# A rebuilt beginning: x loaded first, the low parts of the FFN weights checked by matmuls, the first FFN behind the check

## The chip, the cores and the metric

The kernel runs on one core of one Trainium2 chip. The metric is the device time of one execution in microseconds; the median of a few runs is given, and the profile is that of one execution. A core has TensorE (PE, matmuls; PEld its weight loads), VectorE (DVE), ScalarE (ACT), GpSimd (POOL) and SyncE (SP), which here issues every transfer. They run side by side and wait for one another on semaphores.

## What is computed

A transformer layer on x of shape (8, 512, 512), attention and FFN in parallel on the same normalised input:

```
xn  = (x - mean(x)) / sqrt(var(x) + 1e-5)
q, k, v = split(xn @ Wqkv.T)          # 16 heads of 32, rotary embedding on q and k
att = softmax(q k.T / sqrt(32) + causal mask) v
g   = (xn @ gate_w.T) * gate_s        # gate_w, up_w: (1408, 512), entries -1, 0, 1
u   = (xn @ up_w.T) * up_s
ffn = ((silu(g) * u) @ down_w.T) * down_s
out = x + att @ WO.T + ffn
```

All inputs are float32.

## The kernel before, in words

Products of float32 precision are made from float16 halves. Each operand a is split into a high part (the float16 of a) and a low part (what is left), and a product is three matmuls: high x high, low x high, high x low (`TERMS`). The FFN weights are small integers, whose low part is zero; where that is so the third matmul can be left out. The kernel finds this out at run time: it reads a flag, and a branch on TensorE (`pe.If(... lo_flag ...)`) goes on with either all of `TERMS` or the first two. All matmuls of `gate`, `up` and `down` ahead of the word `known` in TensorE's order use three.

Work goes by batches of x (eight of 512 rows, each four tiles of 128 rows). For a batch b the steps are:

- `x_stats:b.t` (VectorE), `rstd` (GpSimd), `normalise` (ScalarE), `turn_x` (TensorE transposes a tile), `x_hi` (ScalarE) and `x_lo` (VectorE): xn, transposed, in halves.
- `project_qk:b.g.which` and `project_v:b.t` (TensorE). q and k go by four groups g of four heads: `rope_cos`, `rope_swap` (VectorE), `rope_sin`, `rope_add` (GpSimd), `qk_hi` (ScalarE), `qk_lo` (GpSimd). v: `v_hi` (ScalarE), `v_lo` (VectorE).
- attention of a group in three rounds r: `scores` (TensorE), `max` (VectorE), then `split_max`, `turn_max`, `max_t`, `scores_t` (TensorE, the same scores transposed), `exp`, `p_hi` (ScalarE), `p_lo` (VectorE), `values` (TensorE, attention times v and the row sums), `norm` (VectorE), `a_hi`, `a_lo`.
- FFN: eleven chunks c of `gate` and `up` (TensorE, banks `ps_f[0]` and `ps_f[1]`), `tanh` (ScalarE), `times_gate`, `times_up` (VectorE), `h_hi` (ScalarE), `h_lo` (GpSimd); then for each tile t `down0` and `down1`, `down_scale`, `out`, `add_x`, `add_out`, and the store.

The order of the steps on each engine is written out by hand in strings: `FIRST_PE`, `FIRST_DVE`, `FIRST_ACT`, `FIRST_POOL`, `FIRST_SP` for the first batch, and `BATCH_*` for each later one (an index of -1 is the batch before, 1 the next). Every engine takes its steps strictly in that order, and a step waits on the semaphores of its operands.

The weights arrive as float32 in 26 pieces (`q0`, `k0`, `v0`, `v1`, `p1` to `p3` for the other groups of q and k, `g0` to `g10` with a chunk of gate and up each, `d0` to `d5`, `o0`, `o1`), all loaded by SP at the beginning in the order `LOADS`. They are split in place: the halves of one piece are written over words of the piece before. So `w_hi:n` (ScalarE, line 811) waits for `w_lo` of the piece before (VectorE, line 638), and `w_lo:n` for `w_hi:n`; only `d5` has a place of its own. Both stand among the other steps in the engines' orders.

The flag is made by `w_max` (VectorE, one reduction over the low part of each of the 17 FFN pieces), `max_of_all`, `gather` (GpSimd, `partition_all_reduce`, line 952) and `flag`.

## Time and profile before

| what | before |
|---|---|
| median of 3 runs | 1237.49 us (1235.34 to 1237.67) |
| the profiled execution | 1236.96 us, of which its span 1235.2 us |
| TensorE busy in the span | 1169.1 us, 95% |
| VectorE busy | 853.3 us, 69% |
| ScalarE busy | 577.1 us, 47% |
| GpSimd busy | 554.7 us, 45% |
| mean granted TensorE clock | 0.986 |

A busy time is the sum over an engine's instructions with overlaps counted once; a matmul's own duration (some 379 ns for 512 columns) is longer than the step from one to the next, since they are pipelined, so what a matmul costs in a stream is read from start to start. The span begins with the first instruction and ends with the last; the time of an execution has 1.8 us more around it.

### The profile page before, as it was taken

The numbers are of one execution on the slowest core, as the hardware profiler recorded it, in microseconds if no ns is written. First come the engines' busy times: TensorE is split into PE (matmuls) and PEld (weight loads), VectorE is DVE, ScalarE is ACT, GpSimd is POOL, SyncE is SP. The second block draws the span as 40 slices with busy tenths as digits, with TensorE's granted clock in tenths as the row PEclk, the third lists the DMA queues.
The fourth block names the chain that finished last, engine by engine and source line by source line (L and its number), as shares of the span: only waits on it lengthen the run. The fifth ranks groups of instructions, "written<-read, shape, count | busy, mean of one in ns | idle before, by whom it ended". The sixth has DMA issues, their size and how long they took to land.

```text
span 1235.2 us, 28989 instructions
## 1 busy us (share of the span) xinstructions
PE 1169.1 (95%) x12718; PEld 576.1 (47%) x12718; DVE 853.3 (69%) x1217; ACT 577.1 (47%) x619; POOL 554.7 (45%) x456
## 2 busy tenths in 40 slices
...
GB/s 365 120 2 1 2 35 28 10 44 1 36 19 27 27 1 40 14 53 2 19 36 18 35 2 36 18 36 19 10 35 14 48 2 19 19 19 35 2 1 69
DMA packets 18273, 40.72 MB, mean 33 GB/s; under 512 B 2272, under 2 KB 2272, under 8 KB 18144
## 3 DMA queue, kind: packets, MB, share of 16 engines
...
## 4 chain that ended last, share of the span: by engine, by line
PE 75%; POOL 9%; issue 6%; DVE 3%; ACT 2%; SPq 2%; DMA 2%; POOLq 0%; ACTq 0%; DVEq 0%
PE ps_f L541 12%; PE ps_f L553 11%; PE ps_a L423 10%; PE ps_f L570 7%; PE ps_f L587 7%; PE ps_a L440 6%; PE ps_s L458 5%; PE ps_s L486 4%; PE ps_a L515 4%; POOL x_sin L920 3%; PE ps_s L463 3%; PE ps_s L497 2%; PE ps_a L522 2%; POOL x_cos L925 2%; DMA x_in<-x_dram 2%
## 5 line engine op out<-in xcount | busy, mean ns | idle before, releaser
L727 DVE TENSOR_TENSOR probs<-probs,p_hi 128x2048 f16<-128x2048 f32 (+1 forms) x96 | 195.6, 2046 | 76.7 <-ACT p_hi L855 76.0
L714 DVE TENSOR_REDUCE top<-ps_s 128x4 f32<-128x2048 f32 (+3 forms) x128 | 187.6, 1486 | 38.0 <-PE ps_s L463 37.0
L850 ACT ACTIVATE probs<-ps_s,smalls 128x2048 f32<-128x2048 f32 (+1 forms) x96 | 161.3, 1680 | 101.3 <-PE ps_s L497 101.3
L920 POOL TENSOR_TENSOR x_sin<-x_sin,rope_s 128x512 f32<-128x512 f32 x64 | 120.1, 1877 | 184.7 <-DVE x_sin L704 184.7
L942 POOL TENSOR_TENSOR hT<-inner,hT 128x512 f16<-128x512 f32 x88 | 131.4, 1493 | 130.1 <-ACT hT L875 128.8
L423 PE MATMUL ps_a<-xT,w_all 128*128 128x512 f16 x768 | 177.1, 382 | 2.4 <-DVE xT L687 1.4
L541 PE MATMUL ps_f<-xT,w_all 128*128 128x512 f16 x748 | 176.1, 379 | 0.4 <-DVE inner L744 0.4
L553 PE MATMUL ps_f<-xT,w_all 128*128 128x512 f16 x748 | 175.9, 379 | 0.1
L855 ACT ACTIVATE p_hi<-probs 128x2048 f16<-128x2048 f32 (+1 forms) x96 | 156.0, 1625 | 2.2
L570 PE MATMUL ps_f<-w_all,hT 128*128 128x512 f16 x660 | 151.7, 379 | 0.5 <-POOL hT L942 0.5
L423 PEld LDWEIGHTS ps_a<-xT,w_all 128*128 128x128 f16 x768 | 73.6, 99 | 83.7 <-issue 3.8
L440 PE MATMUL ps_a<-w_all,xT 128*128 128x512 f16 x384 | 90.1, 393 | 22.5 <-DVE w_all L638 22.5
L930 POOL TENSOR_TENSOR qkT<-x_cos,qkT 128x512 f16<-128x512 f32 x64 | 98.2, 1545 | 29.4 <-ACT qkT L839 22.7
L937 POOL TENSOR_TENSOR aT<-spread,aT 128x512 f16<-128x512 f32 x32 | 37.0, 1158 | 164.8 <-ACT aT L861 164.8
L553 PEld LDWEIGHTS ps_f<-xT,w_all 128*128 128x128 f16 x748 | 71.5, 98 | 82.9 <-DVE inner L750 0.3
L541 PEld LDWEIGHTS ps_f<-xT,w_all 128*128 128x128 f16 x748 | 69.2, 98 | 74.8 <-DVE inner L744 3.4
L861 ACT ACTIVATE aT<-spread 128x512 f16<-128x512 f32 x32 | 20.1, 630 | 164.7 <-PE ps_f L587 114.8
L570 PEld LDWEIGHTS ps_f<-w_all,hT 128*128 128x128 f16 x660 | 61.9, 98 | 70.9 <-POOL hT L942 2.1
L868 ACT ACTIVATE inner<-ps_f,smalls 128x512 f32<-128x512 f32 x88 | 60.0, 681 | 69.4 <-PE ps_f L541 68.0
L587 PE MATMUL ps_f<-w_all,aT 128*128 128x512 f16 x384 | 86.5, 379 | 0.0
L925 POOL TENSOR_TENSOR x_cos<-x_cos,x_sin 128x512 f32<-128x512 f32 x64 | 83.9, 1310 | 4.5
L697 DVE TENSOR_TENSOR x_cos<-ps_a,rope_s 128x512 f32<-128x512 f32 x64 | 44.2, 690 | 59.5 <-PE ps_a L423 59.5
...
## 6 DMA issues: line engine op xcount, KB each, us to landing
...
```

The costliest lines, as they stand in the source:

```text
L423: last = nc.tensor.matmul(ps_a[which][:, :], mine, xT[:, xp, k, :], start=(k == 0 and (xp, wp) == TERMS[0]), stop=(k == KT - 1 and (xp, wp ...
L440: last = nc.tensor.matmul(ps_a[t % 2][:, :], xT[:, xp, k, t * P:(t + 1) * P], weight(f"v{k // 2}", wp)[:, k % 2 * DIM:(k % 2 + 1) * DIM], ...
L541: last = nc.tensor.matmul(ps_f[0][:, :], weight(f"g{c}", wp)[:, k * P:(k + 1) * P], xT[:, xp, k, :], start=(k == 0 and (xp, wp) == inner_t ...
L553: last = nc.tensor.matmul(ps_f[1][:, :], weight(f"g{c}", wp)[:, (KT + k) * P:(KT + k + 1) * P], xT[:, xp, k, :], start=(k == 0 and (xp, wp ...
L570: last = nc.tensor.matmul(ps_f[t % 2][:, :], hT[:, t, hp, c, :], weight(f"d{c // 2}", wp)[:, c % 2 * DIM:(c % 2 + 1) * DIM], start=(c == 0 ...
L587: last = nc.tensor.matmul(ps_f[t % 2][:, :], aT[:, ap, g, t * P:(t + 1) * P], weight(f"o{g // 2}", wp)[:, g % 2 * DIM:(g % 2 + 1) * DIM], ...
L714: last = nc.vector.tensor_reduce(top[:, i, :], ps_s[:, :, at:at + (i + 1) * P], AX.X, ALU.max)
L727: nc.vector.tensor_tensor(p_lo_s[r], probs[r][:, :, :], p_hi_s[r][:, :, :], ALU.subtract).then_inc(p_lo, 1)
L850: nc.scalar.activation(probs[r][:, :, :], ps_s[:, :, 0:T_WIDTH[r]], ACT.Exp, bias=p_shift[:, :], scale=SCORE).then_inc(exp_done, 1)
L855: nc.scalar.activation(p_hi_s[r][:, :, :], probs[r][:, :, :], ACT.Copy).then_inc(p_hi, 1)
L920: nc.gpsimd.tensor_tensor(x_sin[:, :], x_sin[:, :], rope_s[:, 1, :], ALU.mult).then_inc(qk_sin, 1)
L942: nc.gpsimd.tensor_tensor(hT[:, :, LO, c, :], inner[:, c % 2, :].rearrange("p (t q) -> p t q", t=TILES), hT[:, :, HI, c, :], ALU.subtract) ...
```

## The change

- `LOADS`: the four tiles of x come ahead of `q0`; the scales come later, `d5` later.
- `rstd` works on two tiles at a time (four operations for a pair, where there were three for a tile), and `normalise` waits for a pair.
- ScalarE applies a Tanh to one column at the very beginning, which loads its function table.
- `w_max`, `max_of_all` and `gather` are removed. In their place `w_check:n` on TensorE multiplies the low part of each FFN piece by its own transpose, in blocks of 128 x 128, all added up in one region of `ps_f[0]`: its diagonal is a sum of squares. `lo_diag` (VectorE) takes the diagonal, `turn_flag` (TensorE) sums it over partitions with a matrix of -1, and `flag` (VectorE) makes the number that the branch reads.
- `known` moves in TensorE's order from the end of the first batch to behind `scores_t:0.1.2`. All `gate`, `up` and `down` now come after it; their waits for split weights are gone.
- The order strings are written anew, of the first batch and of the later ones. In the first batch the statistics of batch 1 (`x_stats:1.0`, `1.1`) no longer stand ahead of `w_lo:v0`. In later batches `values` 1 and 2 of the last group and its `norm` come behind the first `scores` of the next batch, `turn_x:1.2` and `1.3` ahead of `scores_t:0.3.0`, and both `project_qk:1.0` ahead of `scores_t:0.3.1`.

```diff
-LOADS = ("x0", "x1", "q0", "k0", "x2", "x3", "rope", "v0", "v1", "scales", "p1", "g0", "p2", "g1", "g2", "p3", "g3", "g4", "g5",
-         "g6", "g7", "d5", "g8", "g9", "g10", "d0", "d1", "d2", "d3", "d4", "o0", "o1")
+LOADS = ("x0", "x1", "x2", "x3", "q0", "k0", "rope", "v0", "v1", "p1", "g0", "p2", "g1", "g2", "p3", "scales", "g3", "g4", "g5",
+         "g6", "g7", "g8", "g9", "g10", "d5", "d0", "d1", "d2", "d3", "d4", "o0", "o1")
 FIRST_SP = """
-    load_x:1.0 load_x:1.1 load_x:1.2 load_x:1.3 load_x:2.0 load_x:2.1 load_res:0.0 load_row
+    load_x:1.0 load_x:1.1 load_row load_x:1.2 load_x:1.3 load_x:2.0 load_x:2.1 load_res:0.0 load_res:0.1
 FIRST_PE = """
...
+    turn_x:0.0 turn_x:0.1 turn_x:0.2 turn_x:0.3 project_qk:0.0.0 project_qk:0.0.1 project_v:0.0 w_check:g0
+    project_v:0.1 w_check:g1 project_v:0.2 w_check:g2 scores:0.0.0 project_v:0.3 w_check:d5 w_check:g3
+    project_qk:0.1.0 scores:0.0.1 w_check:g4 w_check:g5 scores:0.0.2 w_check:g6 turn_max:0.0 scores_t:0.0.0
+    w_check:g7 project_qk:0.1.1 scores_t:0.0.1 w_check:g8 w_check:g9 scores_t:0.0.2 values:0.0.0 w_check:g10
+    scores:0.1.0 w_check:d0 scores:0.1.1 w_check:d1 values:0.0.1 w_check:d2 scores:0.1.2 w_check:d3 turn_max:0.1
+    scores_t:0.1.0 w_check:d4 values:0.0.2 turn_flag scores_t:0.1.1 project_qk:0.2.0 scores_t:0.1.2 known
+    project_qk:0.2.1 gate:0.0 up:0.0 values:0.1.0 values:0.1.1 values:0.1.2 gate:0.1 up:0.1 scores:0.2.0 gate:0.2
...
+    scores:0.3.2 gate:0.10 up:0.10 turn_max:0.3 turn_x:1.2 turn_x:1.3 scores_t:0.3.0 down0:0.0 project_qk:1.0.0
+    project_qk:1.0.1 scores_t:0.3.1 down1:0.0 down0:0.1 scores_t:0.3.2 down1:0.1 values:0.3.0
 BATCH_PE = """
...
+    scores:0.0.0 values:-1.3.1 values:-1.3.2 down0:-1.2 scores:0.0.1 project_v:0.0 project_v:0.1 scores:0.0.2
...
 FIRST_DVE = """
-    x_stats:0.0 x_stats:0.1 w_lo:q0 x_lo:0.0 w_lo:k0 x_stats:0.2 x_stats:0.3 x_lo:0.1 x_lo:0.2 x_lo:0.3 x_stats:1.0
-    x_stats:1.1 w_lo:v0 rope_cos:0.0.0 rope_swap:0.0.0 scales rope_cos:0.0.1 w_lo:v1 rope_swap:0.0.1 w_lo:p1 w_lo:g0
...
+    x_stats:0.0 x_stats:0.1 x_stats:0.2 x_stats:0.3 w_lo:q0 w_lo:k0 x_lo:0.0 x_lo:0.1 w_lo:v0 x_lo:0.2 x_lo:0.3
+    w_lo:v1 w_lo:p1 rope_cos:0.0.0 rope_swap:0.0.0 w_lo:g0 rope_cos:0.0.1 scales w_lo:p2 rope_swap:0.0.1 v_lo:0.0
+    w_lo:g1 w_lo:g2 v_lo:0.1 w_lo:p3 v_lo:0.2 w_lo:d5 w_lo:g3 max:0.0.0 w_lo:g4 rope_cos:0.1.0 rope_swap:0.1.0
+    w_lo:g5 max:0.0.1 w_lo:g6 max:0.0.2 split_max:0.0 w_lo:g7 x_stats:1.0 v_lo:0.3 w_lo:g8 x_stats:1.1
+    rope_cos:0.1.1 rope_swap:0.1.1 w_lo:g9 p_lo:0.0.0 w_lo:g10 w_lo:d0 max:0.1.0 w_lo:d1 p_lo:0.0.1 w_lo:d2
+    max:0.1.1 w_lo:d3 max:0.1.2 split_max:0.1 w_lo:d4 p_lo:0.0.2 w_lo:o0 lo_diag norm:0.0 flag p_lo:0.1.0
+    rope_cos:0.2.0 rope_swap:0.2.0 w_lo:o1 p_lo:0.1.1 rope_cos:0.2.1 rope_swap:0.2.1 p_lo:0.1.2 times_gate:0.0
...
 BATCH_DVE = """
...
+    max:0.0.0 norm:-1.3 max:0.0.1 v_lo:0.0 v_lo:0.1 max:0.0.2 split_max:0.0 v_lo:0.2 v_lo:0.3 rope_cos:0.1.0
...
+            def w_check(name):
+                if name == "d5":
+                    pe.wait_ge(w_last_lo, 1)
+                else:
+                    pe.wait_ge(w_lo, NUMBER[name] + 1)
+
+                lo = weight(name, LO)
+                for k in range(dict(PIECES)[name] // P):
+                    last = nc.tensor.matmul(ps_f[0][:, 0:P], lo[:, k * P:(k + 1) * P], lo[:, k * P:(k + 1) * P],
+                                            start=(name == first_checked and k == 0), stop=False, skip_group_check=True)
+                last.then_inc(lo_checked, 1)
+
+            def turn_flag():
+                pe.wait_ge(lo_diagonal, 1)
+                nc.tensor.matmul(ps_f[1][0:HD, 0:P], minus[:, 0:HD], lo_squares, start=True, stop=True).then_inc(lo_turned, 1)
...
-                if b == 0:
-                    pe.wait_ge(w_lo, NUMBER[f"g{c}"] + 1)
...
-            def w_max(name):
...
-                nc.vector.tensor_reduce(lo_max[:, n:n + 1], weight(name, LO), AX.X, ALU.max,
-                                        apply_absolute_value=True).then_inc(lo_maxed, 1)
...
+            def lo_diag():
+                dve.wait_ge(lo_checked, len(INNER_PIECES))
+                nc.vector.tensor_tensor(lo_squares, ps_f[0][:, 0:P], ident[:, :], ALU.mult).then_inc(lo_diagonal, 1)
...
             def norm(a):
                 dve.wait_ge(valued, 3 * a + 3)
                 dve.wait_ge(aT_lo, a)
+                if a == 0:
+                    dve.wait_ge(lo_turned, 1)
...
+            nc.scalar.activation(lo_any[:, 0:1], p_shift[:, :], ACT.Tanh).then_inc(table_loaded, 1)
...
-            def rstd_of(b, t):
...
+            def rstd_of(b, u):
+                at, pair = 2 * b + u, slice(2 * u, 2 * u + 2)
...
-            def gather():
-                pool.wait_ge(lo_maxed, len(INNER_PIECES) + 2)
-                nc.gpsimd.partition_all_reduce(lo_any[:, 1:2], lo_any[:, 0:1], P,
-                                               bass.bass_isa.ReduceOp.max).then_inc(lo_gathered, 1)
```

## Rows read from the trace of the kernel before

**Rows 1.** The page, busy time, share of the span and instructions of each engine.

```profile
PE 1169.1 (95%) x12718; PEld 576.1 (47%) x12718; DVE 853.3 (69%) x1217; ACT 577.1 (47%) x619; POOL 554.7 (45%) x456
```

**Rows 2.** What TensorE waited for, whole span: us, times, longest.

```profile
PE ps_a L440 <- DVE w_all L638: 22.5, 1, 22.5
PE ps_s L458 <- POOL qkT L930: 11.8, 8, 5.8
```

**Rows 3.** What TensorE waited for between 222 and 1180 us.

```profile
PE ps_s L486 <- ACT mT L844: 6.0, 6, 1.0
PE ps_s L458 <- POOL qkT L930: 3.8, 6, 0.7
```

**Rows 4.** Busy time by stretch, one batch: PE, PEld, DVE, ACT, POOL; clock, DMA, GB/s.

```profile
222.00:365.00 143.00, 141.29 (x1576) 70.03 (x1575) 99.81 (x146) 68.75 (x74) 69.34 (x55) 1.00 0.08 24
```

**Rows 5.** VectorE in order of time: start, us, line, operation, idle before.

```profile
40.34 0.69 DVE L681 BATCH_NORM_STATS2 norms<-x_in 128x6 f32<-128x512 f32 x1 [21.97 <-DMA x_in<-x_dram]
...
76.45 2.22 DVE L638 SCALAR_TENSOR_TENSOR w_all<-w_all 128x1024 f16<-128x1024 f32 x1
...
91.91 0.95 DVE L733 RECIPROCAL spread<-ps_a 128x128 f32<-128x128 f32 x1
```

**Rows 6.** The chain that ended last, up to 60 us: start, us, what.

```profile
24.11 16.20 DMA x_in<-x_dram
```

**Rows 7.** GpSimd in order of time, around the reduction over partitions.

```profile
197.90 0.38 POOL L952 PARTITION_ALL_REDUCE lo_any<-lo_any  x1 [5.79 <-issue]
205.02 1.15 POOL L930 TENSOR_TENSOR qkT<-x_cos,qkT 128x512 f16<-128x512 f32 x1 [6.74 <-issue]
```

**Rows 8.** TensorE in order of time, from several stretches.

```profile
18.43 7.40 PE L423 MATMUL ps_a<-xT,w_all 128*128 128x512 f16 x24 [1.42 <-DVE xT L687]
...
63.11 0.62 PE L463 MATMUL ps_s<-mask,ident_b 128*128 128x128 bf16 x8
63.56 2.75 PE L440 MATMUL ps_a<-w_all,xT 128*128 128x512 f16 x12
...
211.25 1.47 PE L458 MATMUL ps_s<-qkT 32*128 32x512 f16 x12 [5.79 <-POOL qkT L930]
...
213.04 7.39 PE L440 MATMUL ps_a<-w_all,xT 128*128 128x512 f16 x24
...
329.33 1.89 PE L541 MATMUL ps_f<-xT,w_all 128*128 128x512 f16 x8
331.06 1.89 PE L553 MATMUL ps_f<-xT,w_all 128*128 128x512 f16 x8
...
1201.29 0.51 PE L486 MATMUL ps_s<-qkT 32*128 32x256 f16 x12 [2.06 <-ACT probs L850]
```

**Rows 9.** ScalarE in order of time, its first instruction.

```profile
5.70 1.28 ACT L816 ACT_TABLE_LOAD   x1 [5.70 <-POOL norms L915]
```

**Rows 10.** Groups of instructions by line: busy, mean ns of one | idle before.

```profile
L727 DVE TENSOR_TENSOR probs<-probs,p_hi 128x2048 f16<-128x2048 f32 x64 | 154.7, 2417 | 68.3 <-ACT p_hi L855 67.6
L714 DVE TENSOR_REDUCE top<-ps_s 128x4 f32<-128x2048 f32 (+3 forms) x128 | 187.6, 1486 | 38.0 <-PE ps_s L463 37.0
L704 DVE STREAM_SHUFFLE x_sin<-ps_a 128x512 f32<-128x512 f32 x64 | 46.9, 732 | 0.2
L638 DVE SCALAR_TENSOR_TENSOR w_all<-w_all 128x1024 f16<-128x1024 f32 x23 | 33.2, 1443 | 2.9 <-ACT w_all L811 2.9
L811 ACT ACTIVATE w_all<-w_all 128x1024 f16<-128x1024 f32 x23 | 24.2, 1051 | 11.9 <-DVE w_all L638 11.8
L647 DVE TENSOR_REDUCE smalls<-w_all 128x1 f32<-128x1024 f16 x16 | 19.2, 1208 | 0.0
L721 DVE TENSOR_TENSOR m<-top,m 128x16 bf16<-128x16 f32 x32 | 13.2, 411 | 1.1
```

**Rows 11.** Busy time by stretch, columns as in rows 4.

```profile
40.00:60.00 20.00, 11.64 (x54) 4.67 (x55) 14.95 (x21) 9.73 (x12) 10.99 (x12) 0.67 0.01 3
...
42.00:120.00 78.00, 70.95 (x698) 33.61 (x699) 70.05 (x83) 46.26 (x50) 36.70 (x28) 0.93 0.01 2
...
16.00:90.00 74.00, 49.60 (x380) 22.02 (x384) 43.77 (x51) 30.02 (x33) 23.80 (x19) 0.84 0.34 133
```

More of the change, by code:

```diff
@@ L3 @@
 import numpy as np
-import concourse.bass as bass
 from concourse import mybir
@@ L100 @@
-    project_qk:1.0.1 scores_t:0.3.2 down1:0.0 down0:0.1 values:0.3.0 values:0.3.1 values:0.3.2 down1:0.1
+    scores:0.0.0 values:-1.3.1 values:-1.3.2 down0:-1.2 scores:0.0.1 project_v:0.0 project_v:0.1 scores:0.0.2
+    project_v:0.2 project_v:0.3 turn_max:0.0 project_qk:0.1.0 scores_t:0.0.0 project_qk:0.1.1 scores_t:0.0.1
+    down1:-1.2 down0:-1.3 scores_t:0.0.2 down1:-1.3 scores:0.1.0 out:-1.0 out:-1.1 scores:0.1.1 out:-1.2
+    values:0.0.0 scores:0.1.2 values:0.0.1 values:0.0.2 out:-1.3 turn_max:0.1 gate:0.0 scores_t:0.1.0
@@ L101 @@
+    down0:0.0 project_qk:1.0.0 project_qk:1.0.1 scores_t:0.3.1 down1:0.0 down0:0.1 scores_t:0.3.2 down1:0.1
+    values:0.3.0
 """
 FIRST_DVE = """
-    x_stats:0.0 x_stats:0.1 w_lo:q0 x_lo:0.0 w_lo:k0 x_stats:0.2 x_stats:0.3 x_lo:0.1 x_lo:0.2 x_lo:0.3 x_stats:1.0
-    x_stats:1.1 w_lo:v0 rope_cos:0.0.0 rope_swap:0.0.0 scales rope_cos:0.0.1 w_lo:v1 rope_swap:0.0.1 w_lo:p1 w_lo:g0
-    v_lo:0.0 w_max:g0 w_lo:p2 v_lo:0.1 max:0.0.0 w_lo:g1 v_lo:0.2 max:0.0.1 w_lo:g2 v_lo:0.3 times_gate:0.0
-    rope_cos:0.1.0 max:0.0.2 split_max:0.0 rope_swap:0.1.0 w_lo:p3 times_gate:0.1 w_max:g2 rope_cos:0.1.1
@@ new lines @@
+    rope_cos:0.3.1 rope_swap:0.3.1 p_lo:0.2.0 times_gate:0.5 times_up:0.5 p_lo:0.2.1 p_lo:0.2.2 times_gate:0.6
+    times_up:0.6 norm:0.2 times_gate:0.7 times_up:0.7 max:0.3.0 times_gate:0.8 x_stats:1.2 times_up:0.8 x_stats:1.3
+    max:0.3.1 times_gate:0.9 times_up:0.9 max:0.3.2 split_max:0.3 times_gate:0.10 times_up:0.10 x_lo:1.0 x_lo:1.1
+    x_lo:1.2 x_lo:1.3 x_stats:2.0 x_stats:2.1 p_lo:0.3.0 rope_cos:1.0.0 rope_swap:1.0.0 rope_cos:1.0.1
+    rope_swap:1.0.1 down_scale:0.0 p_lo:0.3.1 down_scale:0.1 p_lo:0.3.2
```

203 lines of the change are left out of this document (88 added, 115 removed).

## The prediction

> **What bounds the kernel now.** I read the page first: TensorE is busy for 95% of the span, the next engine, VectorE, for 69% [rows 1]. So time can come off only where TensorE idles, where it runs at half clock, or where matmuls go. The list of what TensorE waited for gives the idle time: one wait of 22.5 us for a split weight and eight waits, 11.8 us in all, for the low part of q and k head the list [rows 2]. The same list over 222 to 1180 us holds some 10 us, 9.8 of it in two rows [rows 3], and a batch there fills 141.3 of 143.0 us [rows 4]. So nearly everything that a schedule can save lies ahead of 215 us, and there are two holes in it.
>
> The first: VectorE sits idle for 21.97 us until 40.34 us [rows 5], because `x_stats:1.0` stands ahead of `w_lo:v0` in its order. The tile was asked for at 24.11 us, behind every weight load of the same queue, and landed 16.20 us later [rows 6]. All engines that need v wait with it.
>
> The second: GpSimd's reduction over partitions, which makes the flag. It starts after 5.79 us of idle time, and the next `qk_lo` after 6.74 us more, although its data were ready [rows 7]. TensorE ran out of work and waited 5.79 us for that q and k before `scores` of batch 1 at 211.25 us; the 24 matmuls behind it took 7.39 us, where full clock makes 5.2 [rows 8].
>
> **The change, part by part.** I price it at TensorE's arrival at `scores` of batch 1, 211.25 us before.
>
> *Matmuls removed.* `gate` and `up` of batch 0 go from 12 to 8 products (22 steps, 88 matmuls), `down` of its first two tiles from 33 to 22 each (22 matmuls): 110 in all. Eight at full clock step in 1.73 us (329.33 to 331.06), 0.216 each [rows 8]: 23.8 us.
>
> *Matmuls added.* 132 products of 128 columns (16 pieces of eight, d5 with four), and one that turns the flag. Eight of this width step in 0.45 us (63.11 to 63.56 [rows 8]), 0.056 each: 7.4 us. They stand where TensorE will be waiting for pieces anyway, so they cost nothing there; without that cover, 7.4 us.
>
> *Start.* With x loaded first, all four tiles land some 1 us after the second does now. The table load (1.28 us, in front of the first normalise [rows 9]) moves into the wait for x, and the pair-wise rstd replaces twelve small GpSimd operations by eight. Normalising four tiles in a row, turning and splitting them brings the first projection to about 16 us from 18.43 [rows 8]; bounds 14 and 18.4.
>
> *When are the checked weights split?* Each piece is a strict alternation: ScalarE's high part (1.05), then VectorE's low part (1.44 mean, 1.2 alone, up to 2.2 in some rows [rows 5, 10]), then the next piece. For the 20 pieces from v1 to d4 that alone is 20 x 2.5 = 50 us. VectorE's own queue is longer, though the 17 reductions of low parts (1.21 each [rows 10]) are gone from it. From 16 us until `w_lo:d4` it holds 20 low parts (28.9), d5 (1.0), 14 operations of 512 columns (four v_lo, four rope_cos, four swaps, two x_stats with their aggregates; 14 x 0.7 = 9.8, plus 0.7 for aggregates and scales), the maxima of two groups with their splits (2 x (4 x 1.49 + 2 x 0.41) = 13.5) and two long p_lo (4.8): 58.7 us [rows 10]. Between 42 and 120 us, doing such a mix, VectorE was busy 70.05 of 78.00 us, 90% [rows 11]; 58.7/0.9 = 65, so d4 is split at 81 us. Bounds: no idle at all and every low part at 1.2, 16 + 54 = 70; every low part at 2.2 and the same idle, 98. I take 81, as the mean duration is measured in just this neighbourhood.
>
> *From there to the FFN.* Behind d4 on VectorE stand p_lo (1.3), w_lo:o0 (1.4), the diagonal product (below 0.7), then norm:0.0 (a reciprocal of 0.95 [rows 5], four small shuffles and a product, about 3.1 with their hand-overs) ahead of the flag's three tiny operations. `project_qk:0.2.0` waits for that norm: TensorE is let go at about 87 us, does it (2.6) and a `scores_t` (0.9), and reads the flag at 90.5 us; VectorE has it at 88. So the flag itself costs nothing; the norm and the weights do. The branch was inside the 5.79 us wait before [rows 8], so it costs 0 to 5.8; I take 1.
>
> *Work behind the flag until `scores` of batch 1.* 22 gates and ups (39.2), five projections (13.2), four halves of down (9.9), attention of groups 2 and 3 with what is left of group 1, less two `values` moved into the next batch (21.3), four turns of x (1.8): 85.4 us, from the steps in [rows 8] and their neighbours. VectorE has some 67 us in that stretch, so TensorE sets it. On SP's queue `load_row` now stands ahead of `load_x:1.2` and waits for w_lo:o1, near 95 us; the load behind it can't start before `turn_x:1.0`, late in the batch, so it costs nothing. Waits: 3 us, between the 1.7 of a steady batch [rows 3, 4] and some 6 us in 120 to 200 us now. Half clock after the idle time ahead of it: the 24 matmuls at 18.43 took 7.40 us against 24 x 0.216 = 5.2 [rows 8], so 2 us.
>
> A rule speaks against the change here. The granted clock, over the stretch of 40 to 60 us that follows and ends the 22.5 us wait, was 0.67, a mean of half and full [rows 11]. The Trainium skill (TensorE: Matmul & The Clock Gate, "The HAM clock gate") says that half rate is the default and that only activity releases it. By that rule the sparse stretch ahead of the flag would run cold, which the second rival prices at 1219 us in place of 1200.
>
> Arrival: 90.5 + 1 + 85.4 + 3 + 2 = 181.9 us. Against 211.25 that is 29.3. Less 1.8 us for the two `values` that now come after it, plus 2.7 for the cold 24 matmuls (and first scores) behind the old 5.79 us wait [rows 8], which are not cold now: **30 us** saved.
>
> *Steady batches.* The orders are rewritten with the same products, so at best 10 us of waits vanish [rows 3]. `project_qk` of the next batch is earlier and its ropes no longer stand behind a p_lo; that should remove the wait of 0.7 for qkT, 3.8 in all. Against that, `turn_x:1.2` and `1.3` now precede `scores_t:0.3.0`; they fill the 1.0 us wait for mT, but need x_lo, and mT comes after one more ScalarE copy: I take no gain. `norm` of the last group is now behind `max:0.0.0`, and `project_v:0.0` behind it, with almost no slack: 0 to 2 us a batch. Sum: 3 us saved, bounds 10 saved and 14 lost (seven times 2). Tail: `scores_t` in the last batch waited 2.06 us for an exp [rows 8]; a `down` and both halves of the next now stand between, so 2 us saved.
>
> Sum: 30 + 3 + 2 = 35. The profiled execution took 1236.96 us (span 1235.2), the median of the runs is 0.5 above it: 1237 - 35 = 1202; my estimates of waits are on the careful side (walking the four queues from one piece to the next gives d4 at 78 us, not 81), so I say **1200 us**.
>
> **Rivals.**
> 1. *The new batch order saves more*: all 10 us of [rows 3] go, and d4 is split at 74. 1202 - 7 - 7 = 1188. For it: each wait in a steady batch has one releaser and at most 1.0 us. Against: the tight norm.
> 2. *The stretch ahead of the flag runs cold.* TensorE has 47 us of full-clock work between 16 and 88; all at half clock is 94, and the flag is read at 110 instead of 90.5: 1200 + 19 = 1219. Against it: between 16 and 90 us now, with 22.5 us of idle time in it, the mean clock was still 0.84 [rows 11].
> 3. *GpSimd slows every low part* to 2.2 us: d4 at 98, 1217. For it: the row at 76.45 us [rows 5]; against: the mean is 1.44 [rows 10].
> 4. *The norm gates each batch (ends slower).* If `project_v:0.0` waits for max, norm and their neighbours, the batch grows. From 5.3 us a batch over my forecast, in seven batches, the gain is gone (37/7); at 6 us it is 1200 + 42 = 1242. What stands ahead of that norm is one reduction of 2.3 us, so 2 us a batch are plausible (1214), 5 hardly.
> 5. *The change doesn't do what it says*: the flag reads as set, the three-product branch runs, 132 extra matmuls in each of eight batches instead of the 110 now: 946 x 0.216 = +204, about 1430. The checked sums are of exact zeros, so I hardly believe it.
> 6. *The branch stalls.* It has no 5.79 us wait to hide in any more [rows 8]; at all of that, 1205, inside the likeliest case's range. The Trainium skill (Runtime: NRT & Kernel Launch, "Instruction fetch mechanics") says that a taken branch out of the fetched instructions waits for their fetch; no row here shows it apart.
>
> **How the numbers follow.** Likeliest, rival 6 within it: 0.66 (1192 to 1209). Rival 1: 0.13. Rivals 2 and 3: 0.08 and 0.06. Rival 4: 0.05, of which 0.03 at 2 us a batch is still faster. Rival 5: 0.01. The rest, 0.01, small mishaps that add up to no change. The range takes in rival 1 and most of rivals 2 and 3: 1187 to 1216. This kernel's runs tell about 0.2% from no change: faster 0.96, same 0.01, slower 0.03 (0.02 of rival 4, and rival 5).
>
> **What would show it.** VectorE's idle time before 40 us gone and v0 split by 16; GpSimd without its reduction; `w_lo:d4` done near 81 us; TensorE's first FFN matmul near 93; 176 matmuls in `gate` and `up` of batch 0; `scores` of batch 1 near 182; in the batches after, qkT waits gone and perhaps a wait of `project_v` for the norm. Wrong would be: d4 after 95, a clock near half until 90, or a batch longer than 143 us.

## The result, and the profile after

| what | before | after |
|---|---|---|
| median | 1237.58 us (1235.34 to 1239.2, 4 runs) | 1227.07 us (1225.62 to 1227.82, 4 runs) |
| profiled execution, span | 1236.96, 1235.2 us | 1227.24, 1225.5 us |
| `scores` of batch 1 starts at | 211.25 us | 187.58 us |
| from one batch to the next, steady | 143.25 us | 145.63 us |
| from `scores` of batch 7 to the end | 161.56 us | 164.17 us |

The ratio is 0.9915, with an interval of 0.9897 to 0.9933. The kernel became 10.5 us faster, not 37: the direction was forecast, the size was not, and 1227 lies outside the stated range. The table holds the account. Batch 1 starts 23.7 us earlier. Its own period shrinks by 0.5 us (146.11 to 145.62), because before it held the half-clock matmuls. Then five periods lose 2.37 us each and the last stretch 2.6 us: 23.67 + 0.49 - 11.85 - 2.61 = 9.7 us, the difference of the two spans.

First the page of the changed kernel, its line of busy times, beside [rows 1]:

```profile
PE 1156.4 (94%) x12741; PEld 575.3 (47%) x12741; DVE 839.7 (69%) x1201; ACT 582.4 (48%) x620; POOL 579.1 (47%) x423
```

TensorE works 12.7 us less and the span is 9.7 us shorter, so the matmuls that went did take their time along, and idle time did not shrink on top of it. Where the idle time is now is in the list of what TensorE waited for, whole span (us in total, times, longest), beside [rows 2]:

```profile
PE ps_s L461 <- POOL qkT L946: 15.4, 16, 1.2
PE ps_a L406 <- DVE xT L698: 11.7, 8, 2.0
...
PE ps_a L426 <- issue: 5.9, 2, 3.4
```

The 22.5 us wait is gone and no single wait is longer than 3.4 us but the one for x at the very start (9.5 us). In its place stand many short ones, and one that names no producer: "issue" before a projection, twice. The same list over 196 to 1160 us, beside [rows 3]:

```profile
PE ps_s L461 <- POOL qkT L946: 13.9, 14, 1.2
PE ps_a L406 <- DVE xT L698: 8.3, 6, 1.4
PE ps_a L518 <- issue: 3.5, 7, 0.5
```

A batch waited 1.7 us in two places; it now waits 3.9 us in four: 1.4 for the low part of x ahead of `turn_x:1.2`, 1.2 for q and k at `scores:0.1.0`, 0.8 for them at the next batch's `scores:0.0.0`, and 0.5 at a `values`. The wait for mT is gone, as the new order meant it to be. The stretch of [rows 4] reads, with the columns given there:

```profile
222.00:365.00 143.00, 139.45 (x1567) 69.35 (x1568) 98.93 (x146) 67.38 (x72) 69.31 (x51) 1.00 0.08 24
```

TensorE is at full clock and has lost 1.84 us of work in the same 143 us. It is idle time, not slower matmuls.

Now the beginning, TensorE in order of time (start, us, line, operation, idle before), beside [rows 8]:

```profile
16.83 7.94 PE L426 MATMUL ps_a<-xT,w_all 128*128 128x512 f16 x24 [1.41 <-DVE xT L698]
...
87.07 0.22 PE L547 MATMUL ps_f<-spread,minus 128*32 128x128 bf16 x1
...
90.21 2.75 PE L426 MATMUL ps_a<-xT,w_all 128*128 128x512 f16 x12 [1.22 <-DVE spread L752]
...
93.44 0.40 PE L500 MATMUL ps_s<-ident_b,mask 128*128 128x128 bf16 x4
97.27 1.01 PE L426 MATMUL ps_a<-xT,w_all 128*128 128x512 f16 x2 [3.44 <-issue]
100.79 3.92 PE L426 MATMUL ps_a<-xT,w_all 128*128 128x512 f16 x10 [2.50 <-issue]
104.54 1.67 PE L558 MATMUL ps_f<-xT,w_all 128*128 128x512 f16 x7
```

The branch stands behind the row at 93.44, whose four matmuls are through at 93.67 (they step in 0.23). From there to the first `gate` at 104.54 are 10.9 us, for twelve matmuls that take 2.6 us at full clock. So the branch costs 8.3 us: 3.44 + 2.50 of idle time, cut by two matmuls in the middle, and some 2.3 us because those matmuls step at about twice their time. VectorE in the stretch ahead of it, beside [rows 5]:

```profile
81.40 1.22 DVE L657 SCALAR_TENSOR_TENSOR w_all<-w_all 128x1024 f16<-128x1024 f32 x1
...
86.21 0.29 DVE L662 TENSOR_TENSOR spread<-ps_f,ident 128x128 bf16<-128x128 f32 x1 [1.18 <-PE ps_f L541]
87.42 0.96 DVE L746 RECIPROCAL spread<-ps_a 128x128 f32<-128x128 f32 x1 [0.92 <-PE ps_f L547]
...
90.46 0.14 DVE L671 CAST lo_flag<-lo_any 32x1 int32<-32x1 f32 x1
```

`w_lo:d4` is the row at 81.40, the diagonal that at 86.21, the flag is ready at 90.6. And busy time by stretch, columns as in [rows 4] with the clock as the third number from the end, beside [rows 11]:

```profile
40.00:60.00 20.00, 15.82 (x182) 9.05 (x181) 16.40 (x23) 11.44 (x11) 6.09 (x7) 0.83 0.03 10
60.00:80.00 20.00, 11.64 (x237) 7.56 (x235) 18.11 (x12) 12.74 (x13) 6.72 (x3) 0.91 0.01 2
80.00:100.00 20.00, 12.05 (x143) 6.23 (x143) 16.15 (x26) 13.87 (x12) 5.50 (x3) 0.76 0.05 16
16.00:90.00 74.00, 55.78 (x633) 30.60 (x633) 59.59 (x72) 42.91 (x44) 23.10 (x16) 0.88 0.34 135
```

The stretch ahead of the flag is sparse but not cold: 0.88 on average, against 0.84 before.

Last, the two new waits of a batch. TensorE at both, late in batch 1 (`turn_x:1.2`) and in batch 2 (`scores:0.1.0`), and GpSimd and VectorE ahead of the later one:

```profile
312.43 1.23 PE L406 MATMUL ps_a<-ident,x_in 128*128 128x128 f32 x8 [1.39 <-DVE xT L698]
...
368.46 0.83 PE L461 MATMUL ps_s<-qkT 32*128 32x512 f16 x12 [1.17 <-POOL qkT L946]
```

```profile
355.54 1.27 POOL L936 TENSOR_TENSOR x_sin<-x_sin,rope_s 128x512 f32<-128x512 f32 x1 [14.42 <-DVE x_sin L715]
...
359.44 3.34 POOL L936 TENSOR_TENSOR x_sin<-x_sin,rope_s 128x512 f32<-128x512 f32 x1 [1.28 <-DVE x_sin L715]
362.86 1.27 POOL L941 TENSOR_TENSOR x_cos<-x_cos,x_sin 128x512 f32<-128x512 f32 x1
364.09 4.32 POOL L946 TENSOR_TENSOR qkT<-x_cos,qkT 128x512 f16<-128x512 f32 x2
```

```profile
359.36 2.29 DVE L738 TENSOR_TENSOR probs<-probs,p_hi 128x2048 f16<-128x2048 f32 x1
...
363.67 2.60 DVE L738 TENSOR_TENSOR probs<-probs,p_hi 128x2048 f16<-128x2048 f32 x1 [1.28 <-ACT p_hi L866]
```

GpSimd's last `qk_lo` ends at 368.41 and `scores:0.1.0` starts at 368.46. The GpSimd operations that lie beside a `p_lo` are long: 3.34 us for a `rope_sin`, where the one at 355.54 took 1.27, and 4.32 for two `qk_lo`, where a `qk_lo` alone took 1.15 us [rows 7].

### The profile page after: what moved, and what is told of

Its sections match the earlier page's. It is cut to its first block, busy times and chain, and to the rows that moved or that the text cites. A ratio compares the mean times of both kernels' runs of the same rounds, so it can differ in the third digit from the quotient of the medians.

```text
span 1225.5 us, 28955 instructions
## 1 busy us (share of the span) xinstructions
PE 1156.4 (94%) x12741; PEld 575.3 (47%) x12741; DVE 839.7 (69%) x1201; ACT 582.4 (48%) x620; POOL 579.1 (47%) x423
## 4 chain that ended last, share of the span: by engine, by line
PE 60%; issue 17%; POOL 16%; DVE 5%; ACT 1%; DMA 0%; SPq 0%; POOLq 0%; DVEq 0%; ACTq 0%
PE ps_f L570 10%; PE ps_f L558 9%; PE ps_a L426 8%; POOL x_sin L936 7%; PE ps_f L584 7%; PE ps_f L601 7%; PE ps_s L461 4%; POOL x_cos L941 3%; POOL qkT L946 3%; PE ps_a L518 3%; PE ps_s L489 3%; PE ps_s L466 3%; PE ps_a L525 2%; PE ps_s L500 2%; POOL aT L953 1%
## 5 line engine op out<-in xcount | busy, mean ns | idle before, releaser
L936 POOL TENSOR_TENSOR x_sin<-x_sin,rope_s 128x512 f32<-128x512 f32 x64 | 153.0, 2391 | 263.0 <-DVE x_sin L715 263.0
L738 DVE TENSOR_TENSOR probs<-probs,p_hi 128x2048 f16<-128x2048 f32 (+1 forms) x96 | 206.9, 2156 | 38.0 <-ACT p_hi L866 37.7
L558 PE MATMUL ps_f<-xT,w_all 128*128 128x512 f16 x704 | 166.5, 379 | 0.0
L570 PE MATMUL ps_f<-xT,w_all 128*128 128x512 f16 x704 | 166.4, 379 | 0.0
L958 POOL TENSOR_TENSOR hT<-inner,hT 128x512 f16<-128x512 f32 x88 | 103.5, 1176 | 121.0 <-ACT hT L886 120.9
L946 POOL TENSOR_TENSOR qkT<-x_cos,qkT 128x512 f16<-128x512 f32 x64 | 124.1, 1947 | 9.3 <-ACT qkT L850 8.8
L426 PEld LDWEIGHTS ps_a<-xT,w_all 128*128 128x128 f16 x768 | 74.4, 99 | 94.1 <-issue 14.5
L570 PEld LDWEIGHTS ps_f<-xT,w_all 128*128 128x128 f16 x704 | 66.9, 98 | 73.9
L558 PEld LDWEIGHTS ps_f<-xT,w_all 128*128 128x128 f16 x704 | 65.7, 98 | 69.4
L757 DVE SCALAR_TENSOR_TENSOR inner<-inner,ps_f 128x512 f32<-128x512 f32 x88 | 60.0, 682 | 45.2 <-ACT inner L879 43.2
L886 ACT ACTIVATE hT<-inner 128x512 f16<-128x512 f32 x88 | 55.0, 625 | 75.7 <-DVE inner L763 75.6
L855 ACT ACTIVATE mT<-ps_s 128x512 bf16<-128x512 bf16 x32 | 19.1, 596 | 148.8 <-PE ps_s L474 148.8
L461 PE MATMUL ps_s<-qkT 32*128 32x512 f16 (+3 forms) x1536 | 70.0, 299 | 20.4 <-POOL qkT L946 15.4
```

What stands on the lines that cost most here:

```text
L426: last = nc.tensor.matmul(ps_a[which][:, :], mine, xT[:, xp, k, :], start=(k == 0 and (xp, wp) == TERMS[0]), stop=(k == KT - 1 and (xp, wp ...
L461: nc.tensor.matmul(ps_s[:, h, at:at + width], qkT[rows, par, 0, qp, i * P:(i + 1) * P], qkT[rows, par, 1, kp, 0:width], start=(n == 0 and ...
L558: last = nc.tensor.matmul(ps_f[0][:, :], weight(f"g{c}", wp)[:, k * P:(k + 1) * P], xT[:, xp, k, :], start=(k == 0 and (xp, wp) == inner_t ...
L570: last = nc.tensor.matmul(ps_f[1][:, :], weight(f"g{c}", wp)[:, (KT + k) * P:(KT + k + 1) * P], xT[:, xp, k, :], start=(k == 0 and (xp, wp ...
L738: nc.vector.tensor_tensor(p_lo_s[r], probs[r][:, :, :], p_hi_s[r][:, :, :], ALU.subtract).then_inc(p_lo, 1)
L936: nc.gpsimd.tensor_tensor(x_sin[:, :], x_sin[:, :], rope_s[:, 1, :], ALU.mult).then_inc(qk_sin, 1)
```

## The experiments

"Period" below is the time from `scores` of one batch to that of the next, "start" that of batch 1; both are read from TensorE in order of time. Ratios are to the kernel before, run on the same chip in the same series.

### Which half of the change did what

**New beginning, old batches.** From the changed kernel, with all `BATCH_*` orders and the last part of the `FIRST_*` orders of before:

```diff
 BATCH_PE = """
-    scores:0.0.0 values:-1.3.1 values:-1.3.2 down0:-1.2 scores:0.0.1 project_v:0.0 project_v:0.1 scores:0.0.2
+    scores:0.0.0 project_v:0.0 project_v:0.1 scores:0.0.1 project_v:0.2 project_v:0.3 scores:0.0.2 project_qk:0.1.0
...
```

> The changed kernel with the orders of the later batches (and the tail of the first batch that fits them) as they were before; the start, the check by products and the branch stay. Theory A (the new batch orders lose 2.4 us in each batch and 2.6 us in the last): batch period back to 143.3 us from 145.6, time 1227 - 14 = 1213, range 1210 to 1216. Rival (the period follows from how the batches are entered, or from the pair-wise rstd, and not from the orders): period stays near 145.6, time 1225 to 1229.

Measured: 1238.98 us, ratio 1.0006 (0.9993 to 1.002); start 189.1, periods 146.3 to 147.9. Neither theory holds. The start kept its gain and the batches lost it all, to a wait that neither kernel has. What TensorE waited for between 200 and 1060 us:

```profile
PE ps_f L556 <- DVE inner L755: 17.2, 6, 3.0
PE ps_s L487 <- ACT mT L853: 6.0, 6, 1.0
PE ps_s L459 <- POOL qkT L944: 4.3, 5, 1.6
```

The hybrid keeps one thing of the change that it should not: the pair-wise `rstd`. In the old order `x_stats:1.3` stands behind `max:0.3.1`; ScalarE's `normalise:1.2` now waits for the pair, so for that too, and `tanh:0.9` stands behind it, and the `gate` whose bank it frees behind that. So this run says nothing about the old orders as such; the next two do.

**Old batches, statistics one step earlier.** The same, with `x_stats` of the second pair moved ahead:

```diff
-    p_lo:0.2.2 norm:0.2 times_gate:0.7 times_up:0.7 max:0.3.0 times_gate:0.8 x_stats:1.2 times_up:0.8 max:0.3.1
-    x_stats:1.3 times_gate:0.9 times_up:0.9 max:0.3.2 split_max:0.3 times_gate:0.10 times_up:0.10 x_lo:1.0 x_lo:1.1
+    p_lo:0.2.2 norm:0.2 times_gate:0.7 times_up:0.7 max:0.3.0 x_stats:1.2 times_gate:0.8 x_stats:1.3 times_up:0.8
+    max:0.3.1 times_gate:0.9 times_up:0.9 max:0.3.2 split_max:0.3 times_gate:0.10 times_up:0.10 x_lo:1.0 x_lo:1.1
```

> As the run with the new start and the old batch orders (whose gates waited 2.9 us a batch, because ScalarE stood in front of normalise:1.2 until the pair's second statistics, behind max:0.3.1, were done), but with x_stats:1.2 and 1.3 of a later batch on VectorE where the changed kernel has them, ahead of times_up:0.8. Theory A: the gates' wait of 2.9 us goes, the period comes to 143.3 to 143.8 us, time 1212 to 1217. Rival (the old orders can't keep their period with pair-wise rstd, as the statistics now delay times_gate or the maxima): 145 to 147 us a batch, 1224 to 1236.

Measured: 1234.07 us, ratio 0.9967 (0.9953 to 0.9981), periods 145.5 to 148.8. The wait for `inner` became 13.5 us in place of 17.2, no more: the pair's `rstd` also stands behind `h_lo:0.8` on GpSimd. The rival holds: with pairs, the old orders can't keep their period by this move.

**Old batches, `rstd` by the tile.** The changed kernel's beginning, with the old orders and the old `rstd` together:

```diff
-            def rstd_of(b, u):
-                at, pair = 2 * b + u, slice(2 * u, 2 * u + 2)
+            def rstd_of(b, t):
...
-                act.wait_ge(rstd_done, 4 * (2 * b + t // 2 + 1))
+                act.wait_ge(rstd_done, 3 * (b * TILES + t + 1))
```

> The changed kernel's start (x first, the check by products, the branch behind scores_t:0.1.2), with the later batches wholly as before: their orders, and rstd and normalise tile by tile again. Theory A': the period of 143.3 us belongs to the old orders together with tile-wise rstd, so the batches come back to 143.3 us and the time to 1227 - 14 = 1213 (1210 to 1216). Rival (the start itself leaves the later batches slower, through where they are entered): 1224 to 1230.

Measured: 1213.07 us, ratio 0.9796 (0.9778 to 0.9815), start 189.6, period 143.25. TensorE's waits between 200 and 1060 us are in the two places of [rows 3], with 1.0 us each time for mT and 0.7 for q and k but for one of 1.4, in the one batch that took 143.96 us:

```profile
PE ps_s L487 <- ACT mT L853: 6.0, 6, 1.0
PE ps_s L459 <- POOL qkT L941: 4.8, 6, 1.4
```

So the new batches, orders and `rstd` together, cost 14 us against the old ones: 1227.07 - 1213.07, although this kernel starts batch 1 two microseconds later. That is the largest term of the miss.

**Old beginning, new batches.** From before, with the orders of the later batches and of the seam from the change, `rstd` still by the tile:

```diff
 BATCH_PE = """
-    scores:0.0.0 project_v:0.0 project_v:0.1 scores:0.0.1 project_v:0.2 project_v:0.3 scores:0.0.2 project_qk:0.1.0
+    scores:0.0.0 values:-1.3.1 values:-1.3.2 down0:-1.2 scores:0.0.1 project_v:0.0 project_v:0.1 scores:0.0.2
...
```

> The kernel before with only the orders of the later batches (and the tail of the first) of the changed kernel; rstd tile by tile, the flag by the reduction over partitions, the branch at the end of the first batch. Theory A: a batch takes 145.6 us, time 1237.5 + 14 = 1252, range 1247 to 1256. Rival (period not from the orders): 1235 to 1240.

Measured: 1258.03 us, ratio 1.0157 (1.0128 to 1.0187), period 145.63. The same period with either `rstd`: it belongs to the orders. The rest of the 20 us is at the seam, where the wait behind GpSimd's reduction grew from 5.79 [rows 8] to 9.5 us, since the new order puts less work ahead of it.

### What in the new order costs 2.4 us a batch

**`turn_x:1.2` and `1.3` back behind `scores_t:0.3.0`**, on TensorE, and `max_t:0.3` ahead on ScalarE:

```diff
-    scores:0.3.1 gate:0.9 up:0.9 scores:0.3.2 gate:0.10 up:0.10 turn_max:0.3 turn_x:1.2 turn_x:1.3 scores_t:0.3.0
+    up:0.9 scores:0.3.2 gate:0.10 up:0.10 turn_max:0.3 scores_t:0.3.0 turn_x:1.2 turn_x:1.3 down0:0.0 project_qk:1.0.0
```

> The changed kernel with one piece of the batch order undone: turn_x:1.2 and 1.3 behind scores_t:0.3.0 on TensorE, and max_t:0.3 directly behind x_hi:1.0 on ScalarE. Theory A1 (the wait of 1.4 us of turn_x for x_lo takes the place of the old wait of 1.0 us for mT, and costs 0.5 us a batch): period 145.1, time 1223 to 1225. Rival (the wait only moves): 1226 to 1228.

Measured: 1227.11 us, ratio 0.9918 (0.9896 to 0.9941), no change against the kernel after. The wait for x (1.4) went, the one for mT (1.0) came back, and q and k took more. In the profiled execution four of the six periods are 145.4 to 145.7 us, about what they were, and two are 147.5 and 147.0; its start is 184.9. That earlier start isn't the edit's doing: the projection ahead of the branch begins there at 87.86 us in place of 90.21, and what stands ahead of it is the same in both kernels.

**`values:0.0.0` back ahead of `scores:0.1.0`:**

```diff
-    down1:-1.2 down0:-1.3 scores_t:0.0.2 down1:-1.3 scores:0.1.0 out:-1.0 out:-1.1 scores:0.1.1 out:-1.2
-    values:0.0.0 scores:0.1.2 values:0.0.1 values:0.0.2 out:-1.3 turn_max:0.1 gate:0.0 scores_t:0.1.0
+    down1:-1.2 down0:-1.3 scores_t:0.0.2 values:0.0.0 down1:-1.3 scores:0.1.0 out:-1.0 out:-1.1 scores:0.1.1 out:-1.2
+    scores:0.1.2 values:0.0.1 values:0.0.2 out:-1.3 turn_max:0.1 gate:0.0 scores_t:0.1.0 project_qk:0.2.0
```

> The changed kernel with one other piece undone: values:0.0.0 ahead of scores:0.1.0 in the later batches. Theory A2 (the wait of 1.2 us of scores:0.1.0 for the low part of k comes from 5 us less work in front of it; values:0.0.0 gives 1.2 us back): the wait goes, period 144.4 to 144.7, time 1219 to 1222. Rival (values:0.0.0 then waits for its p_lo instead): 1226 to 1229.

Measured: 1219.8 us, ratio 0.9851 (0.983 to 0.9872), period 144.50. Its waits over 200 to 1060 us:

```profile
PE ps_a L405 <- DVE xT L697: 8.3, 6, 1.4
PE ps_s L460 <- POOL qkT L945: 4.8, 6, 0.8
PE ps_a L517 <- issue: 3.1, 6, 0.5
```

The 1.2 us wait at `scores:0.1.0` is gone and 1.13 us a batch with it. Between `project_qk:0.1.1` and the `scores` that needs it there were some 14.5 us of matmuls in the old order, from the first of these rows to the second, and 9.4 in the new, from the third to the wait that ends at 368.46:

```profile
376.29 0.83 PE L486 MATMUL ps_s<-qkT 32*128 32x512 f16 x12
...
390.82 0.82 PE L458 MATMUL ps_s<-qkT 32*128 32x512 f16 x12
```

```profile
357.90 0.67 PE L489 MATMUL ps_s<-qkT 32*128 32x384 f16 x12
```

The chain of rope and split behind that projection took 9.7 us in the old order (376.40 to 386.07) and takes 10.4 in the new: VectorE takes the projection up at 358.00 and the last `qk_lo` ends at 368.41. So the new order leaves 1 us too little. The one `values` moved back makes it 10.6 us, just enough.

**The last `values` and `norm` back in their own batch too:**

```diff
-    scores:0.0.0 values:-1.3.1 values:-1.3.2 down0:-1.2 scores:0.0.1 project_v:0.0 project_v:0.1 scores:0.0.2
+    scores:0.0.0 down0:-1.2 scores:0.0.1 project_v:0.0 project_v:0.1 scores:0.0.2 project_v:0.2 project_v:0.3
```

> As o3 (values:0.0.0 ahead of scores:0.1.0), and values 1 and 2 of the last group and its norm again at the end of their own batch. Theory A3 (the split of these values over the next scores costs the 0.5 us wait without a releaser, and the norm behind max:0.0.0 pushes VectorE's queue): period 143.5 to 144.0 from 144.5, time 1214 to 1217. Rival (the rest comes from turn_x and the mT copy, and the 3 us of work now ahead of the norm only move): 144.4 to 145, 1219 to 1223.

Measured: 1226.07 us, ratio 0.9906 (0.9883 to 0.993), period 145.63: 1.13 us a batch worse than the run above. `scores:0.0.1` now waits for the maximum ahead of it, since less work lies between:

```profile
PE ps_s L460 <- DVE top L724: 6.3, 5, 1.3
```

So putting these `values` and the `norm` into the next batch, the step in which I had seen the danger, is a gain in this order. The old order ends a batch with them and has no such wait, so it holds for this order only. The other 1.25 us a batch are not pinned on one piece: the waits name 1.4 for x against 1.0 for mT, 0.5 of "issue" that before did not have, and 0.1 more for q and k, 1.0 in sum, and what goes with them wasn't tried.

### What the branch costs

**No branch.** Two products at once behind `known`:

```diff
-            with pe.If(pe.value_load(lo_flag[0:1, 0:1], min_val=0, max_val=1) > 0):
-                run(order[known:], TERMS)
-            with pe.Else():
-                run(order[known:], TERMS[:2])
+            run(order[known:], TERMS[:2])
```

> The changed kernel, but TensorE waits for the flag and goes on with two products without reading it: no register load and no branch. The path with three FFN products is left out. Theory B (the branch costs the 5.9 us of idle time without a releaser in front of and inside project_qk:0.2.1, and about 2 us of half clock behind it): 1227 - 8 = 1219, range 1217 to 1221. Rival (that idle time is something else, such as the queue's own fetch of instructions at this place, which would stay): 1225 to 1228.

Measured: 1220.61 us, ratio 0.9862 (0.9834 to 0.9891), start 180.25, 7.3 us earlier. Nothing idles between the projection and the `gate`:

```profile
92.84 2.75 PE L426 MATMUL ps_a<-xT,w_all 128*128 128x512 f16 x12
95.43 1.89 PE L558 MATMUL ps_f<-xT,w_all 128*128 128x512 f16 x8
```

**The two products right behind the test.** The same branch, turned round, so that the path taken here is the one next in memory:

```diff
-            with pe.If(pe.value_load(lo_flag[0:1, 0:1], min_val=0, max_val=1) > 0):
-                run(order[known:], TERMS)
-            with pe.Else():
-                run(order[known:], TERMS[:2])
+            with pe.If(pe.value_load(lo_flag[0:1, 0:1], min_val=0, max_val=1) < 1):
+                run(order[known:], TERMS[:2])
+            with pe.Else():
+                run(order[known:], TERMS)
```

> The changed kernel with the branch turned round: the path with two products stands directly behind the test, the one with three behind it. Theory B3 (what costs is the jump over the three-product code to instructions that are not fetched): the idle time without a releaser falls from 5.9 us to 1 to 3, time 1222 to 1224. Rival B4 (reading the flag into a register and testing it costs the time, wherever the code lies): 1226 to 1228.

Measured: 1220.09 us, ratio 0.9858 (0.9839 to 0.9877), start 180.28: as fast as without any branch. The same place:

```profile
89.34 2.75 PE L426 MATMUL ps_a<-xT,w_all 128*128 128x512 f16 x12 [0.85 <-DVE spread L752]
...
93.18 2.75 PE L426 MATMUL ps_a<-xT,w_all 128*128 128x512 f16 x12 [0.21 <-issue]
```

Waiting for the flag, loading it and testing it cost 0.21 us. What cost 7 us was the jump over the three-product code. No run varied its length. The Trainium skill (Runtime: NRT & Kernel Launch, "Instruction fetch mechanics") says that a taken branch to code that isn't fetched yet must wait for its fetch, and that fetching ahead is purely sequential; the pair of kernels agrees, with 5.94 us of idle time on the far path and 0.21 on the near one.

**The branch one projection later:**

```diff
-    scores_t:0.1.0 w_check:d4 values:0.0.2 turn_flag scores_t:0.1.1 project_qk:0.2.0 scores_t:0.1.2 known
-    project_qk:0.2.1 gate:0.0 up:0.0 values:0.1.0 values:0.1.1 values:0.1.2 gate:0.1 up:0.1 scores:0.2.0 gate:0.2
+    w_check:d4 values:0.0.2 turn_flag scores_t:0.1.1 project_qk:0.2.0 scores_t:0.1.2 project_qk:0.2.1 known gate:0.0
+    up:0.0 values:0.1.0 values:0.1.1 values:0.1.2 gate:0.1 up:0.1 scores:0.2.0 gate:0.2 up:0.2 scores:0.2.1 gate:0.3
```

> The changed kernel with the branch one step later, behind project_qk:0.2.1 (12 matmuls, 2.6 us). Theory B1 (the stall begins when the flag is there, at about 90.6 us, so that queued matmuls cover it): time falls by 2 to 3 us, 1224 to 1225, and the idle time without a releaser from 5.9 to about 3.3. Theory B2 (the stall begins only when TensorE has run empty): 1226 to 1228, the idle time unchanged behind project_qk:0.2.1.

Measured: 1224.61 us, ratio 0.9889 (0.9861 to 0.9917), start 184.94, 2.6 us earlier:

```profile
97.46 0.61 PE L558 MATMUL ps_f<-xT,w_all 128*128 128x512 f16 x2 [1.31 <-issue]
100.97 2.72 PE L558 MATMUL ps_f<-xT,w_all 128*128 128x512 f16 x6 [2.91 <-issue]
```

The idle time fell from 5.94 to 4.2 us although the branch is the same. It reads as if the sequencer takes the branch once the flag is there, while the matmuls handed over earlier run on; what stands ahead of the branch then covers that much of the stall. This isn't shown: in six other kernels with the branch at its place the idle time was 5.6 to 6.6 us, but in the one with a single check, below, it was 3.99 with nothing more queued ahead. So moving code can shorten a stall as well.

### The holes of the beginning, one at a time

**Only the statistics moved.** From before, with `x_stats:1.0` and `1.1` behind `w_lo:p3` (and their `rstd` and `normalise` later), nothing else:

```diff
 FIRST_DVE = """
-    x_stats:0.0 x_stats:0.1 w_lo:q0 x_lo:0.0 w_lo:k0 x_stats:0.2 x_stats:0.3 x_lo:0.1 x_lo:0.2 x_lo:0.3 x_stats:1.0
-    x_stats:1.1 w_lo:v0 rope_cos:0.0.0 rope_swap:0.0.0 scales rope_cos:0.0.1 w_lo:v1 rope_swap:0.0.1 w_lo:p1 w_lo:g0
...
```

> The kernel before with one edit: statistics, rstd and normalise of the first two tiles of batch 1 stand behind w_lo:p3 (VectorE), qk_lo:0.1.0 (GpSimd) and qk_hi:0.1.1 (ScalarE), so that v0 is split at once. The 22.5 us wait goes in both theories. Theory C (the time lies in TensorE's work, so nearly all of it stays won): 1237.5 - 20 = 1217, range 1214 to 1222. Rival (VectorE's queue of splits, reductions and maxima then sets the pace until 120 us, and half or more is given back): 1225 to 1232.

Measured: 1225.28 us, ratio 0.9891 (0.9869 to 0.9913), start 201.2, period 143.24. A 22.5 us hole closed and 12.8 us were kept; TensorE then waited 6.1 us for `probs` and up to 6.5 for q and k. This single move of before gains as much as the whole change: it starts batch 1 some 13.6 us later, and its later batches, left alone, win that back.

**No reduction over partitions.** From before; the flag is read from partition 0 alone:

```diff
-                dve.wait_ge(lo_gathered, 1)
-                nc.vector.tensor_copy(lo_flag[:, :], lo_any[:, 1:2]).then_inc(lo_known, 1)
+                dve.wait_ge(lo_maxed, len(INNER_PIECES) + 2)
+                nc.vector.tensor_copy(lo_flag[:, :], lo_any[:, 0:1]).then_inc(lo_known, 1)
```

> The kernel before without the reduction over partitions on GpSimd; the flag is taken from the maximum of one partition, so what is left out is the check of the other 127. Theory E (GpSimd's 13 us stop is what made TensorE wait 5.79 us ahead of scores of batch 1 and run at half clock behind it): that wait below 1 us, scores of batch 1 at 205 to 206 us, time 1237.5 - 8.5 = 1229. Rival (the wait is that of the branch and the late project_qk, the reduction is hidden): 1235 to 1238.

Measured: 1236.04 us, ratio 0.9987 (0.9975 to 0.9998). GpSimd's 12.5 us of stops are gone, q and k are ready 10 us sooner, and TensorE idles at the same `scores` for another reason:

```profile
204.58 0.37 PE L457 MATMUL ps_s<-qkT 32*128 32x512 f16 x1 [1.34 <-issue]
207.91 0.82 PE L457 MATMUL ps_s<-qkT 32*128 32x512 f16 x11 [2.96 <-issue]
```

The 5.79 us wait [rows 8] and the 4.3 us, which I take for the branch's stall, lay on top of one another. Taking the wait away alone gives only the difference, 1.5 us, and the medians differ by 2.0 (the profiled execution, 1232.32 us, is the shortest of the ten).

**One check in place of seventeen.** From the changed kernel, with `w_check:d4` alone:

```diff
-                dve.wait_ge(lo_checked, len(INNER_PIECES))
+                dve.wait_ge(lo_checked, 1)
```

> The changed kernel with w_check for d4 alone; the check of the other 16 pieces (124 products) is left out. Theory D (the checks lie in TensorE's waits for pieces, VectorE's queue sets when d4 is split): d4 still split at 81 to 83 us, time 1225 to 1228. Rival (the 7 us of products delay scores and values and through them VectorE): 1219 to 1223.

Measured: 1223.84 us, ratio 0.9883 (0.9864 to 0.9902), start 184.22, 3.4 us earlier. Between the two expectations, but the trace puts most of it elsewhere than in the checks:

```profile
89.62 2.75 PE L424 MATMUL ps_a<-xT,w_all 128*128 128x512 f16 x12 [1.22 <-DVE spread L750]
...
97.24 4.11 PE L424 MATMUL ps_a<-xT,w_all 128*128 128x512 f16 x12 [3.99 <-issue]
101.19 1.89 PE L556 MATMUL ps_f<-xT,w_all 128*128 128x512 f16 x8
```

The projection ahead of the branch begins at 89.62 in place of 90.21. That says nothing of the other 124 checking matmuls: kernels with all of them and an edit only behind this place begin it between 87.86 and 90.04 (89.34 with the branch turned round), so no cost of theirs can be told. The other 2.75 us are the stall: one of 3.99 us in place of 3.44 + 2.50, and less half clock behind it. Why the stall came in one piece here isn't shown; the program is 124 matmuls shorter ahead of the branch, and every address behind it moved.

### The best of both

The new beginning, the old batches with `rstd` by the tile, the branch turned round and one projection later:

```diff
-            with pe.If(pe.value_load(lo_flag[0:1, 0:1], min_val=0, max_val=1) > 0):
-                run(order[known:], TERMS)
+            with pe.If(pe.value_load(lo_flag[0:1, 0:1], min_val=0, max_val=1) < 1):
+                run(order[known:], TERMS[:2])
...
-                act.wait_ge(rstd_done, 4 * (2 * b + t // 2 + 1))
+                act.wait_ge(rstd_done, 3 * (b * TILES + t + 1))
```

> As e6, with the branch turned round (the two-product path next to the test) and one step later, behind project_qk:0.2.1. If the gains add up: 1213 - 7 = 1206, range 1203 to 1208. If the branch's cost comes back elsewhere: 1210 to 1214.

Measured: 1207.23 us, ratio 0.9747 (0.9725 to 0.9768), start 182.64, period 143.27. It beats both kernels: 31 us under before, 20 under after. What I had forecast for the change is nearly what its beginning gives once the later batches are left alone and the branch falls through.

## Why the prediction failed, step by step

The sum was 35 us on the profiled execution, 25 more than came. By stretches: 5.8 us of it lie ahead of `scores` of batch 2 (30 forecast, 24.2 measured), 19.5 behind (5 saved forecast in the batches and the tail, 14.5 lost).

- **Steady batches, the step that failed.** "The same products, so at best 10 us of waits vanish" and 3 saved, with bounds of 10 saved and 14 lost. Measured: 2.37 us lost in each full period, over the 2 us a batch that the bound allowed. I looked for the price in the `norm`; its move is a gain in the new order, once `values:0.0.0` stands back. It was in what I had costed at a gain: I reasoned that `project_qk` of the next batch comes earlier and that q and k would no longer be waited for. That held for group 0 no better than before (0.8 for 0.7), and I did not ask the same of group 1, whose cover the new order cuts from 14.5 to 9.4 us, under the 10.4 that its chain takes. The run with `values:0.0.0` moved back shows 1.13 of the 2.37 us. For `turn_x` I had named the low part of x as a need and still taken it as no loss. It costs 1.4 where mT cost 1.0, and moving it back left the time as it was. What makes up the rest of the 2.37 us stays open.
- **The branch, mis-sized.** 1 us taken from 0 to 5.8, and 2 us of half clock as a term of its own; the place shows 8.3 for both, and the start comes 7.3 us earlier without it. The bound was the wait that had hidden it. It left out the half clock of the matmuls behind the stall (2.3 us), and it took a wait for a ceiling although nothing in the trace of before said that the stall would end with it. The sixth rival named the mechanism, with too small a price.
- **The way to the flag, 3.2 us late** (93.7 for 90.5). `w_lo:d4` is done at 82.6 for 81, which is 1.6. The rest is hand-overs that I had not put in the sum: the diagonal waits 1.18 us for the last check, and `norm:0.0`, which here also waits for `turn_flag`, another 0.92.
- **The work behind the branch** took 85.6 us net of it (101.97 to 187.58), where 85.4 with 3 of waits was forecast; that step was sound, and careful by 3 us. The one wait there is 1.4 us. And the sum was high: 22 `gate` and `up` at the 1.73 us of [rows 8] make 38.1 us, not 39.2. The 2 us of half clock were right in size but belonged to the stall.
- **What held:** both holes of the beginning are gone, the first projection starts at 16.83 for 16, the flag's reading costs nothing beside the norm, the checks nothing that can be told from the scatter of the start, and the 2.06 us wait of the last batch went. There it did not help: another `scores_t` waits 1.8 us for mT, and the last stretch is 2.6 us longer.

**The rivals.** A batch order that saves more: refuted, by its period. A cold stretch: the granted clock between 40 and 80 us was 0.83 and 0.91, then 0.76 around the stall, the two levels mixed, so no cold stretch as a whole. The Trainium skill (TensorE: Matmul & The Clock Gate, "The HAM clock gate") says that half rate is the default and that activity releases it; the trace agrees on single stretches, the first 24 matmuls (7.78 us from 16.83, for 5.2 at full clock) and those behind the branch. GpSimd slowing each low part: the mean of the 23 of full width is 1.33 us, not 2.2. The flag read as set: no, `gate` ran 704 matmuls, two products in every batch. The batch that grows: this came, at 2.4 us and not by the mechanism named, so short of the 5.3 us that would have turned the sign.
